# A graph network's filler edges: node numbers and records spread over the tables in place of one node in every lane

### What is the reference?

```python
x = _layernorm(x + _L0_gnn_ref(x, edge_index, edge_attr_2, ...))      # messages of src rows, softmax weights, sum by dst
x = _layernorm(x + _L1_gnn_ref(x, W_self, W_neigh, src, dst))         # h_sparse[src], segment_sum by dst
x = _layernorm(x + _L2_gnn_ref(x, Wf, Wb, ..., src, dst, etypes))     # proj[etypes, src] by dst, proj[etypes, dst] by src
x = _layernorm(x + _L3_gnn_ref(x, edge_index, ...))                   # two attention layers, sums by src
```

### What was edited?

The filler code of the src order gets another node number in each column of the fill, 0 to 831, where every one had node 0. The fill is written partition by partition, so that neighbouring lanes of a tile get neighbouring node numbers. The filler records of the dst order take node, type row and attributes from the real edges' records in `rec_d` (the same partition, column by column, then again from the first), where all had those of the first edge. Two small loads of the first edge fall away. The places that make a lane count for nothing (word 2 of a record, -1, and place 128 in a code) stay.

```diff
-    NO_EDGE = struct.unpack("f", struct.pack("i", (1 << 29) | (1 << 11)))[0]
+    NO_EDGE = (1 << 29) | (1 << 11)
...
-            weight(first_src, src_real.rearrange("(a n) -> a n", a=1)[0:1, 0:1].partition_broadcast(P), "first_edge")
-            weight(first_attr, attr[0:1, :].partition_broadcast(P), "first_edge")
...
-            pool.memset(slots_s[:, 0:T], NO_EDGE).then_inc(sem("fill"), 1)
+            pool.iota(ss_i[:, 0:T], [[1 << 12, T]], base=NO_EDGE, channel_multiplier=0).then_inc(sem("fill"), 1)
...
             dve.wait_ge(sem("fill"), 2)
-            dve.wait_ge(sem("first_edge"), 32)
-            link(nc.vector.tensor_copy(sd3_i[:, :, 0:1], bc(first_src.unsqueeze(1), [P, TP, 1])))
-            link(nc.vector.tensor_copy(sd3[:, :, 3:5], bc(first_attr.unsqueeze(1), [P, TP, 2])))
+            r3 = rec_d.rearrange("p (f w) -> p f w", w=KD)
+            r3_i = rec_d.bitcast(i32).rearrange("p (f w) -> p f w", w=KD)
+            for a, b in ((0, EC), (EC, TP)):
+                link(nc.vector.tensor_copy(sd3_i[:, a:b, 0:2], r3_i[:, 0:b - a, 0:2]))
+                link(nc.vector.tensor_copy(sd3[:, a:b, 3:5], r3[:, 0:b - a, 3:5]))
             dve.sem_inc(sem("fill_edge"), 1)
```

More of the change, by code:

```diff
@@ L1 @@
-import struct
 from contextlib import ExitStack
@@ L172, in gnn_program @@
         raw0 = small[:, 272:272 + G * HEADS]
-        first_src = small[:, 296:297].bitcast(i32)
-        first_attr = small[:, 297:299]
         next_i = small[0:P - 1, 300:301].bitcast(i32)
```

### What did one profiled run look like?

How to read it: one execution, slowest core, us unless ns; L and a number is a source line. 1 busy time by engine, 2 the same in 40 slices (tenths; PEclk the granted TensorE clock), 3 DMA queues, 4 the chain that set the end, 5 groups by cost and what they waited for, 6 DMA issues and landing times.

```text
span 7230.2 us, 80704 instructions
## 1 busy us (share of the span) xinstructions
PE 4654.7 (64%) x17709; PEld 3315.1 (46%) x17709; DVE 4645.6 (64%) x11319; ACT 1217.5 (17%) x4097; POOL 5145.8 (71%) x5324
## 2 busy tenths in 40 slices
PE   4655555455555896777776555556666666666666
PEld 3433333333333343444444443335656665666655
DVE  7888888777785434555555444446666666666665
ACT  4666663000000100000000000002111112111113
POOL 4777772577777777777776777774777774777774
PEclk7677777777777998999998877777888887888887
DMA  4332222333333466555554333333333333333333
GB/s 104 60 59 56 55 55 35 99 105 106 105 98 102 116 160 147 158 156 157 157 158 109 105 105 105 105 106 85 104 104 104 104 104 83 104 103 104 104 104 78
DMA packets 499439, 753.28 MB, mean 104 GB/s; under 512 B 217890, under 2 KB 351256, under 8 KB 498712
## 3 DMA queue, kind: packets, MB, share of 16 engines
q0 software_dynamic: 236352, 604.00, 31.1%
q1 hardware_dynamic: 262616, 144.15, 7.5%
HBM read 622.95 MB, written 124.79 MB: 103 GB/s over the span
## 4 chain that ended last, share of the span: by engine, by line
PE 30%; issue 21%; POOL 18%; DVE 15%; DMA 6%; SPq 6%; DVEq 4%; ACT 1%; POOLq 0%; ACTq 0%
PE ps L336 19%; POOL rows L254 18%; DVE acc L313 7%; SPq L1539 5%; PE ps L2097 5%; PE ps L1031 4%; DVEq L310 3%; DMA rows<-table3b,slots_s 2%; DMA rows<-table,slots_d 2%; DMA rows<-table3a,slots_s 2%; DVE onehot L275 2%; DVEq L313 1%; SPq L1535 1%; DVE msg L1479 1%; DMA table2f<-big 1%
## 5 line engine op out<-in xcount | busy, mean ns | idle before, releaser
L313 DVE TENSOR_TENSOR acc<-acc,ps 128x256 f32 (+3 forms) x4992 | 1884.7, 378 | 1430.0 <-PE ps L336 953.6
L336 PE MATMUL ps<-rows,onehot 128*128 128x256 f32 (+1 forms) x4992 | 1587.9, 474 | 1217.1 <-issue 625.4
L254 POOL DMA_INDIRECT rows<-table,slots_d x1664 | 1623.4, 976 | 704.4 <-issue 536.8
L336 PEld LDWEIGHTS ps<-rows,onehot 128*128 128x128 f32 x4992 | 1114.9, 234 | 1769.7 <-issue 1176.7
L336 PE MATMUL ps<-msg,onehot 128*128 128x136 f32 (+1 forms) x4992 | 1292.0, 420 | 536.4 <-ACT msg L728 305.4
L336 PEld LDWEIGHTS ps<-msg,onehot 128*128 128x128 f32 x4992 | 989.2, 255 | 829.2 <-DVE msg L751 398.0
L254 POOL DMA_INDIRECT rows<-table3b,slots_s x832 | 809.3, 973 | 269.4 <-issue 196.8
L254 POOL DMA_INDIRECT rows<-table3a,slots_s x832 | 804.7, 967 | 269.8 <-issue 194.9
L254 POOL DMA_INDIRECT rows<-table2b,slots_s x832 | 795.9, 957 | 272.6 <-issue 222.4
L254 POOL DMA_INDIRECT rows<-table2f,slots_d x832 | 793.7, 954 | 262.0 <-issue 219.3
L1458 DVE TENSOR_TENSOR big<-ps,rows 128x512 f32<-128x512 f32 x416 | 287.6, 691 | 736.8 <-DMA rows<-table3b,slots_s 368.8
(11 more groups left out here) (309 smaller groups left out, 4473.5 us busy)
## 6 DMA issues: line engine op xcount, KB each, us to landing
table2f<-big SPq DMA_DIRECT2D x80, 640.0 KB
table2b<-msg SPq DMA_DIRECT2D x200, 256.0 KB, 2.8
rows<-table,slots_d POOLq DMA_INDIRECT x1664
slots_d<-recs_d SPq DMA_DIRECT2D x832, 2.5 KB
rows<-table2f,slots_d POOLq DMA_INDIRECT x832
rows<-table2b,slots_s POOLq DMA_INDIRECT x832
rows<-table3a,slots_s POOLq DMA_INDIRECT x832
rows<-table3b,slots_s POOLq DMA_INDIRECT x832
```

What stands on the lines that cost most here:

```text
L254: nc.gpsimd.indirect_dma_start(out=rows[:, j, 0:width], out_offset=None, in_=table[:, :], in_offset=bass.IndirectOffsetOnAxis(ap=slots[:, ...
L313: added = nc.vector.tensor_tensor(acc[:, bass.ds(b * width, width)], acc[:, bass.ds(b * width, width)], sum_of(s, n, k, width), ALU.add)
L336: last = nc.tensor.matmul(sum_of(s, n, k, width), onehot[:, h, k, :], rhs(k), start=True, stop=True)
```

### What were the times without the change?

| what | value |
|---|---|
| time, median of 3 (lowest to highest) | 7235.03 us (7229.77 to 7239.6) |
| span of the profiled execution | 7230.2 us |
| PE busy | 4654.7 us, 64% |
| DVE busy | 4645.6 us, 64% |
| POOL (GpSimd) busy | 5145.8 us, 71% |
| mean DMA rate | 104 GB/s |
| one indirect gather on POOL (L254) | 954 to 976 ns, x4992 |
| chain that ended last | PE 30%, issue 21%, POOL 18%, DVE 15%, DMA 6% |

### What was expected?

GpSimd's issue of gathers, 1.26 us a tile, was taken to pace every gathering stage. Five stage ends at about 6.6 us each, other terms within 1 us, gave 7235 - 33 = 7202 us, range 7191 to 7215.

### Did it help?

About level: a run takes 0.48% less time than it did.

| | before | after |
|---|---|---|
| time, median of 5 (lowest to highest) | 7231.85 us (7229.77 to 7239.6) | 7199.84 us (7193.87 to 7210.79) |
| ratio to before, 95% interval | | 0.9952 [0.9939, 0.9964] |
| span of the profiled execution | 7230.2 us | 7198.7 us |
| share of the software DMA queue (the gathers and the placing of the codes) | 31.1% | 29.4% |

What follows compares the result with a forecast made beforehand.

Steps and rivals of the forecast that it cites:

- Issue sets the pace and a tail of slow transfers follows it: Every gathering stage: GpSimd issues at 1.26 us a tile; transfers of one-row tiles fall behind, ending the stage later.
- spread rows remove the tail: Last tiles of a stage: with spread rows they should cost what the others cost.
- Five stages count and e1 doesn't: Loss lies on the path in e0, e2f, e2b, e3a, e3b; in e1 code placing follows without waiting for the transfer.
- Five times 6.6 us: Ends of e0, e2f, e2b, e3a and e3b: about 6.6 us lost in each, 33 us the sum.
- filler lanes inside the stages by src are hidden: Groups inside the stages by src: filler lanes there are hidden already, since POOL paces those groups; no size given.
- The fill and the saved loads: The fill costs DVE perhaps 0.5 us more and two small loads are saved; together within 1 us.
- The other side: Stages by src: neighbouring rows jam worse, another 6.6 us each in e2b, e3a, e3b; 7242 us; slower given 0.03.
- put the cost on bytes: Last 20 us of issue: DMA share 0.72 at 84 GB/s, so a byte costs about 2.4 times as much.

Runs made afterwards that it cites:

- e2b: Not a run: a gathering stage of the kernel that reads the src-order codes; its tail went from 14.51 to 6.74 us with the change.
- e3b: Not a run: a gathering stage of the kernel that reads the src-order codes; its tail went from 16.63 to 10.75 us with the change.
- e0: Not a run: a gathering stage of the kernel that reads the dst-order records; its tail went from 21.12 to 17.72 us with the change.
- e1: Not a run: a gathering stage that reads the dst-order records, followed by the placing of codes; its tail went from 14.93 to 7.19 us with the change.
- e2f: Not a run: a gathering stage that reads the dst-order records, released by the last code write; its tail went from 15.64 to 7.55 us with the change.
- e3a: Not a run: a gathering stage of the kernel that reads the src-order codes; its tail went from 16.79 to 10.83 us with the change.

### Why was the prediction right, and where its terms were off?

The main cause of the 32 us: the last 13 of a stage's 832 tiles are empty, and before the change all their 128 lanes, tile after tile, fetched one and the same row. What the runs fit, nearly in every pattern, is that reads of one row are served one after another: a stage that reads one row throughout moves 79 GB/s, 1.66 us a tile or 13.0 ns a read, while GpSimd issues a tile every 1.25 us. The gathers fall behind by 0.41 us a tile just where nothing follows to make it up, and the stage ends later. With spread rows the last product of e2b begins 2.85 us after the last gather's issue in place of 9.54, and the last gather of e3b lands in 3.04 us in place of 8.91.

- Issue sets the pace and a tail of slow transfers follows it; spread rows remove the tail. Right. With the dst records alone spread the kernel took 7220.52 us and only e0, e1 and e2f ended sooner; with the src codes alone it took 7215.73 us and only e2b, e3a and e3b did.
- Five stages count and e1 doesn't. Right. e1's tail fell from 14.9 to 7.2 us, yet e2f's first gather moved by 0.9 us and its first product by 1.1; with e1's 13 last tiles put back to one row the kernel took 7193.53 us against 7199.84 of the change. GpSimd goes from its last gather straight to placing the codes, whose last write releases e2f.
- Five times 6.6 us, read from the distance of the last groups in e2b and from landings of 9.07 and 8.91 us less 2.5 for an ordinary one. The sum held, 31.2 us in the tails against 33, but by terms that were off both ways, and that they made each other up is luck. e0 gave 3.4 us, not 6.5: behind its last gather VectorE still has a backlog of its own, and in the chain after the change it is VectorE's work, without a gather in it, that ends the stage. A landing time was taken for what the stage loses. e2f and e2b gave 8.1 and 7.8 us, not 6.7. Of e2b's, 13 x 0.41 = 5.3 us are the backlog and 0.8 to 1.1 the slower landing of the last tile by itself, 1.1 are the last product (2.68 us in place of 3.76, at a mean granted clock of 0.71 in place of 0.50), and the few tenths left I can't place. The 1.1 us of the clock aren't the rows' doing. e2f is alike: its last product begins 2.85 us after the last gather's issue in place of 10.08, and takes 1.97 us in place of 3.10. e3a and e3b gave 6.0 and 5.9; an ordinary landing at the end of e3b is 3.04 us and not 2.5, and 8.91 - 3.04 is the 5.9.
- That filler lanes inside the stages by src are hidden. Held in e2b for what the kernel has, since its gathers are issued over 1048.1 us before and after; not as a rule: with every second tile of e3a reading one row, its issue took 1079 us in place of 1059.
- The fill and the saved loads, within 1 us together: e0's first gather came 1.0 us sooner, at 74.63 in place of 75.64.
- The other side, that neighbouring rows jam worse: didn't happen. With 128 neighbouring rows in every tile of a phase of e3a the DMA share was 0.36, against 0.34 with the real edges of that stage, and e2b's, e3a's and e3b's tails became shorter by 5.9 to 7.8 us.

The prediction put the cost on bytes, 2.4 times as much for each near the stage's end; that is the wrong unit. With rows of 544 B, one row in all lanes of e0 still cost 1.70 us a tile, against 1.66 with 1 KB. The cost goes nearly with the number of reads of the row.

### What carries over to other kernels?

Padding that points at one row isn't free in a gather. Give empty lanes different rows: two rows in alternate lanes kept a whole stage at the pace of the issue, and a filler row that only changes with the tile took the kernel to 7203.53 us, against 7199.84 with rows spread over the lanes as well. Look for it at the ends of stages, where the DMA share rises while the rate falls; there nothing follows that could hide it, whereas about 390 such tiles among the real ones of a stage cost 20 to 32 us in all. And ask of each tail what follows it: the engine that issues may have gone on long ago, and then what it issues counts in full and what lands late counts for nothing; fetching one in four of the last 12 tiles in five stages took the kernel to 7167.91 us, another 32.

### What did the runs show of the hardware that had not been expected?

- One row read by every lane, tile after tile: 79 GB/s, the same at rows 1024, 1061 and 3000. Two rows read by 64 lanes each: 105 GB/s, set by the issue, at a DMA share of 0.32.
- The time of a tile in which n lanes read one row tile after tile, and the others rows of their own: 1.49 us for 112, 1.56 for 120, 1.66 for 128; 13.0 to 13.3 ns for each read of the row. With rows of 544 B 128 lanes took 1.70 us, 13.3 ns a read. For 96 lanes it was 1.30 and 1.31 us, against GpSimd's 1.25.
- Another row in each tile: full rate, share 0.53 to 0.57 in e1, the landing 0.8 to 1.1 us later. 2 tiles to a row: full rate, share 0.63; 4: 0.81; 8: 0.90. 16: 88 GB/s.
- Where the reads of one row queue up, in the memory, in its controller or on the way, no run here shows.
